# Broadcasts of variance rows in front of the large loads, and unread TensorE multiplications in norms and at the start of a cross attention

## What was changed

Three things are changed.

1. In the first cross attention the queue issues the broadcasts of a quarter's variance rows earlier. Before, the loads of a quarter step stood ahead of both broadcasts. Now in steps 0 and 3 both broadcasts stand ahead of the loads, and in steps 1 and 2 one of them does.
2. A helper multiplies the identity by constants, into a PSUM bank that nothing reads. One such matmul with 256 columns stands before every item of TensorE's first three steps there.
3. In six norms TensorE does 2, 3 or 5 such matmuls with 512 columns after the averaging matmuls. Three stages get a bank of their own for that. In the feed-forward, where the bank is one that had been read, TensorE waits for that read.

```diff
+def keep_busy(nc, S, bank, times, width=HALF):
+    for _ in range(times):
+        nc.tensor.matmul(bank[:, 0:width], block_of(S, "ident"), S.const[:, 0:width], start=True, stop=True)

 def norm_stage(...):
                 nc.tensor.matmul(var[0:feats, h, :], mean, half(square, h),
                                  start=True, stop=True).then_inc(var_ready, 1)
+            if warm is not None:
+                keep_busy(nc, S, *warm)

 # first cross attention, SyncE
                 for k in range(GROUPS):
                     if k:
                         store_deviations(sp, k)
-                    later_loads(nc, S, dram, sp, k)
                     sp.wait_ge(cap_out, 16 * (k + 1))
-                    for m in (2 * k, 2 * k + 1):
-                        ... (the body is now broadcast(m))
+                    broadcast(2 * k)
+                    if 0 < k < GROUPS - 1:
+                        later_loads(nc, S, dram, sp, k)
+                    broadcast(2 * k + 1)
+                    if k in (0, GROUPS - 1):
+                        later_loads(nc, S, dram, sp, k)

 # first cross attention, TensorE
                     for step, i in turn:
+                        if n < 3:
+                            keep_busy(nc, S, r_ps, 1, HALF // 2)

 # norms, by stage
-            norm_stage(nc, S, "n1", ..., ready=added)
+            norm_stage(nc, S, "n1", ..., ready=added, warm=(o_ps[:, 0, :], 3))
+            norm_stage(nc, S, "n2", ..., warm=(idle_ps, 5))
+            norm_stage(nc, S, "n3", ..., warm=(lt_ps[:, 1, :], 3))
+            norm_stage(nc, S, "n4", ..., warm=(idle_ps, 5))
+            norm_stage(nc, S, "r4m", ..., warm=(idle_ps, 3))
+            norm_stage(nc, S, "n5", ..., warm=(y_ps, 2))

 # feed-forward, TensorE
+                    if n == UNITS:
+                        pe.wait_ge(turn_saved, NH2)
```

More of the change, by code:

```diff
@@ L125, in later_loads @@
         sp.dma_start(S.wd[:, 0:4 * 2048], dram["wd"][:, 0:4 * 2048]).then_inc(S.wd_in, 16)
+def keep_busy(nc, S, bank, times, width=HALF):
+    for _ in range(times):
+        nc.tensor.matmul(bank[:, 0:width], block_of(S, "ident"), S.const[:, 0:width], start=True, stop=True)
 def norm_stage(nc, S, name, src, dst, eps, feats=D, centre=None, mean=None, gain=None, shift=None,
-               tables=False, before=None, within=None, ready=None, banks=None, scale=1.0, twice=None, scratch=None):
+               tables=False, before=None, within=None, ready=None, banks=None, scale=1.0, twice=None, scratch=None, warm=None):
     with ExitStack() as own:
@@ L531, in _, with broadcast @@
             def _(sp):
+                def broadcast(m):
+                    if m >= 2:
+                        sp.wait_ge(clip_ready, 2 * m - 2)
+                    for j in range(2):
+                        first = 4 * m + j
+                        rows = dram["caps"].rearrange("(b c) s -> b (c s)", c=NKC)[slice(first, first + 3, 2), 0:SC]
+                        sp.dma_start(cap[64 * j:64 * j + 64, 2 * (m % 2):2 * (m % 2) + 2, :],
+                                     rows.partition_broadcast(64)).then_inc(cap_in[m % 2], 16)
                 for k in range(GROUPS):
@@ L774, in cross_stage @@
             norm_stage(nc, S, "n1", S.xT, S.xn, 1e-5, centre=C("c128"), mean=C("j128"),
-                       within=(inner, block), ready=added)
+                       within=(inner, block), ready=added, warm=(o_ps[:, 0, :], 3))
 def diff_stage(nc, S, dram):
@@ L1094, in diff_stage @@
             x_ps = inner.enter_context(nc.psum_tensor("d1c_x", [128, NH2, HALF], F32))
+            idle_ps = inner.enter_context(nc.psum_tensor("d1c_idle", [128, HALF], F32))
             x_ready, added = sem("x"), sem("added")
@@ L1113, in diff_stage @@
             norm_stage(nc, S, "n2", S.xT, S.xn, 1e-5, centre=C("c128"), mean=C("j128"),
-                       within=(inner, block), ready=added, twice=(S.h, C("ffn_w"), 1.0 + 1e-6, 1e-11))
+                       within=(inner, block), ready=added, twice=(S.h, C("ffn_w"), 1.0 + 1e-6, 1e-11), warm=(idle_ps, 5))
 class Chain:
@@ L1343, in ffn_stage @@
             norm_stage(nc, S, "n3", S.xT, S.xn, 1e-5, centre=C("c128"), mean=C("j128"), tables=True,
-                       within=(inner, block), ready=added, banks=(g_ps, u_ps))
+                       within=(inner, block), ready=added, banks=(g_ps, u_ps), warm=(lt_ps[:, 1, :], 3))
 def context_stage(nc, S):
@@ L1503, in context_stage @@
             y_ps = inner.enter_context(nc.psum_tensor("x3c_y", [128, NH2, HALF], F32))
+            idle_ps = inner.enter_context(nc.psum_tensor("x3c_idle", [128, HALF], F32))
             y_ready, added = sem("y"), sem("added")
@@ L1522, in context_stage @@
             norm_stage(nc, S, "n4", S.xT, S.xn, 1e-5, centre=C("c128"), mean=C("j128"),
-                       within=(inner, block), ready=added, twice=(S.h, C("norm1"), 1.0 + 1e-6, 1e-11))
+                       within=(inner, block), ready=added, twice=(S.h, C("norm1"), 1.0 + 1e-6, 1e-11), warm=(idle_ps, 5))
 def delta_stage(nc, S, dram):
@@ L1759, in delta_stage @@
             c_ps = inner.enter_context(nc.psum_tensor("r4c_c", [128, HALF], F32))
+            idle_ps = inner.enter_context(nc.psum_tensor("r4c_idle", [128, HALF], F32))
             y_ready, x1_ready, c_ready, c_saved = sem("y"), sem("x1r"), sem("c"), sem("cs")
@@ L1782, in _ @@
                 nc.vector.tensor_copy(S.rb1c[:, :], c_ps[0:64, 64:65]).then_inc(c_saved, 1)
-            norm_stage(nc, S, "r4m", x1, h1, 1e-6, mean=C("j128"), gain=C("norm2"), within=(inner, block), ready=x1_ready)
+            norm_stage(nc, S, "r4m", x1, h1, 1e-6, mean=C("j128"), gain=C("norm2"), within=(inner, block), ready=x1_ready, warm=(idle_ps, 3))
         with ExitStack() as inner:
@@ L1933, in experts_stage @@
             x_ready = norm_stage(nc, S, "n5", S.xT, S.xn, 1e-5, centre=C("c128"), mean=C("j128"), tables=True,
-                                 within=(inner, block), banks=(s_ps[0], s_ps[1]))
+                                 within=(inner, block), banks=(s_ps[0], s_ps[1]), warm=(y_ps, 2))
             @block.tensor
```

## The computation

```python
def layernorm(x):                       # between the sublayers
    m = mean(x, -1); v = var(x, -1)
    return (x - m) / sqrt(v + 1e-5)

# sublayer 1: cross attention of x to the context, 2 heads of 64
kx = layernorm(ctx) * ln_x_g + ln_x_b   # (32, 257, 96)
k, v = split(kx @ Wkv.T)                # keys of the context
q = rmsnorm(layernorm(x) @ Wq.T)        # norm of q and k by head
k = rmsnorm(k)                          # sqrt(mean(k*k)), clipped from below
p = softmax(q @ k.T * 64**-0.5 + mask)  # 32 queries, 257 + 32 keys
x = x + (p @ v) @ Wo.T + bo
# then: layernorm; differential attention, 8 heads of 2 x 128
# layernorm; gated feed-forward, 8 experts with hidden size 352, top 2
# layernorm; cross attention; layernorm; delta rule with its own norm and feed-forward
# layernorm; 8 attention experts with top 2
```

## Where the time went without the edit

| | |
|---|---|
| median of the 3 runs | 756.1 us (751.11 to 1040.26) |
| the profiled execution | 744.55 us, span 742.5 us |
| mean granted TensorE clock over the span | 0.927 |
| TensorE (PE) busy | 643.6 us, 87% |
| VectorE (DVE) busy | 444.6 us, 60% |
| ScalarE (ACT) busy | 326.7 us, 44% |
| GpSimd (POOL) busy | 111.7 us, 15% |
| DMA | 33.84 MB, mean 46 GB/s |

### Its profile

One profiled execution on the slowest core, in us unless ns is written; L12 is line 12 of the kernel. 1 busy time (PEld: TensorE's weight loads), 2 busy tenths in 40 slices (PEclk: granted clock), 3 DMA queues, 4 the chain that ended last, 5 costly groups with the idle time before them and its releaser, 6 DMA issues. The chain is left out here.

```text
span 742.5 us, 15569 instructions
## 1 busy us (share of the span) xinstructions
PE 643.6 (87%) x6065; PEld 369.2 (50%) x6065; DVE 444.6 (60%) x1073; ACT 326.7 (44%) x787; POOL 111.7 (15%) x221
## 2 busy tenths in 40 slices
PE   6879969788999768999999686597879999999996
PEld 2335535475767544444443342595335555555552
DVE  2647734336656424466566435754377888988993
ACT  3536633324555552322221326003464666666652
POOL 1211101002222111100000000480021212212210
PEclk9859977999999997999999998799998999999997
DMA  6754340130000000431100000003000010011000
GB/s 185 177 125 136 106 173 1 38 127 1 1 1 1 0 1 0 167 106 35 50 1 0 1 1 1 0 1 115 0 15 19 28 31 24 27 31 36 27 17 15
DMA packets 12874, 33.84 MB, mean 46 GB/s; under 512 B 3321, under 2 KB 6649, under 8 KB 11649
## 3 DMA queue, kind: packets, MB, share of 16 engines
q1 hardware_dynamic: 11618, 28.63, 12.9%
q0 software_dynamic: 1184, 4.23, 1.6%
HBM read 28.29 MB, written 0.59 MB: 39 GB/s over the span
## 5 line engine op out<-in xcount | busy, mean ns | idle before, releaser
L1910 POOL COPY vblk<-e5d_v 32x128 f32<-32x128 f32 x128 | 37.0, 289 | 180.6 <-ACT e5d_v L2163 128.4
L1281 ACT ACTIVATE f2b_sil<-f2b_g_ps 128x512 f32<-128x512 f32 x44 | 26.3, 597 | 80.2 <-PE f2b_u_ps L1259 80.2
L1326 DVE TENSOR_TENSOR f2b_hid<-f2b_sil,f2b_u_ps 128x512 f32<-128x512 f32 x44 | 30.1, 686 | 43.8 <-ACT f2b_sil L1281 43.7
L2198 ACT ACTIVATE e5d_p<-e5d_p 128x512 f32<-128x512 f32 x64 | 40.2, 628 | 19.9 <-DVE e5d_p L2218 19.8
L2214 DVE TENSOR_REDUCE e5d_nmax<-e5d_s_ps 128x16 f32<-128x512 f32 x64 | 44.2, 691 | 7.0 <-PE e5d_s_ps L2091 4.7
L1258 PE MATMUL f2b_g_ps<-h,wd 128*128 128x512 f32 x88 | 46.7, 613 | 1.1 <-DVE f2b_hid L1326 1.1
L1259 PE MATMUL f2b_u_ps<-h,wd 128*128 128x512 f32 x88 | 45.8, 603 | 0.0
L1273 PE MATMUL f2b_y_ps<-f2b_hid,wd 128*128 128x512 f32 x88 | 44.2, 597 | 1.7 <-DVE f2b_hid L1334 1.7
L2218 DVE TENSOR_TENSOR e5d_p<-e5d_s_ps,e5d_nmax 128x512 f32<-128x512 f32 x64 | 44.2, 691 | 2.2
L2091 PE MATMUL e5d_s_ps<-kblk,e5d_qt 64*32 64x256 f32 x1024 | 43.0, 392 | 1.2 <-DVE e5d_t_p L1169 1.2
L2124 PEld LDWEIGHTS e5d_t_o_ps<-vblk,e5d_pt 128*32 128x32 f32 x2048 | 23.1, 112 | 39.1 <-issue 30.0
(11 more groups left out here) (436 smaller groups left out, 1298.4 us busy)
## 6 DMA issues: line engine op xcount, KB each, us to landing
wd<-in_ffn SPq DMA_DIRECT2D x11, 384.0 KB, 5.6
wd<-in_wd SPq DMA_DIRECT2D x1, 4096.0 KB, 15.0
f2b_gate_bc<-gates POOLq DMA_DIRECT2D x8, 512.0 KB, 3.9
kblk<-e5d_kt SPq DMA_DIRECT2D x120, 32.0 KB, 1.9
ytm<-in_y_tm SPq DMA_DIRECT2D x4, 873.0 KB, 7.3
yT<-in_y_t SPq DMA_DIRECT2D x4, 771.0 KB, 10.6
w<-in_qkvo SPq DMA_DIRECT2D x1, 2060.0 KB, 7.6
c_cap<-caps SPq DMA_DIRECT2D x16, 128.5 KB, 8.9
```

The lines of the kernel that those rows point to most:

```text
L1910: return engine(to, v_sb[b * NQ:(b + 1) * NQ, u % 2, :, j * NQ:(j + 1) * NQ] .rearrange("p t (g d) -> p t g d", g=4))
L2198: nc.scalar.activation(p[:, n % 2, :, :], p[:, n % 2, :, :], ACT.Exp, scale=DHS ** -0.5).then_inc(e_ready, 1)
```

## On the chip

New time over old: 0.954, so faster.

The changed kernel took 719.05 us (median of 4 runs, 717.66 to 738.23), beside 754.34 us before in the same comparison: a ratio of 0.954 with a 95% interval of 0.9485 to 0.9595. The profiled executions went from a span of 742.5 to one of 717.1 us, 25.4 us less, and the mean granted clock from 0.927 to 0.963. The medians are over all runs; the ratios and their intervals leave out each kernel's slow runs, those over 1.5% above its fastest, which here are 1040.26 us before and 738.23 us after. Busy time hardly moved: TensorE 644.7 us after 643.6 with 62 more matmul records, VectorE 444.1 after 444.6.

A forecast was written before the change was run, and what follows sets the result against it. The prediction took TensorE to bound the kernel (busy 643.6 of 742.5 us); 15 us at the late stall, 3 at the start and 8 in the norms made 26, so 756.1 - 26 = 730 us, range 717 to 743 us.

The forecast's parts named there:

- the late stall: Late in the first cross attention: broadcasts ahead of the 4 MB load remove idle time and half clock, 15 us.
- The start of the cross attention: First steps: 2.84 us idle goes, ten matmuls cost 10 us but may bring the clock's rise forward; net 3 us gained.
- The norms: Unread matmuls in the norms' idle times keep the clock from falling to 0.50; 8 us gained net.
- terms of 5, 3 and 2 us, less 1: Norms: 5 and 3 us half clock after them, 2 us shorter drops, less 1 us where matmuls outlast the norm.
- The way to the other side: Unread matmuls do not raise the clock, the late clock drop happens anyway, only the 7 us stall is saved: 762 us.
- the first term: Late stall of the first cross attention: idle time and half clock both go, 15 us.
- the second: Start of the first cross attention's steps: net 3 us gained, anything from 5 lost to 8 gained.
- the third: Norms: unread matmuls in the idle times hold the clock up, 8 us in the sum.

The follow-up runs named there:

- The second comparison: The changed kernel run again without an edit, against the kernel before: 727.56 us beside 749.28, ratio 0.9631.
- the one that differs from it only later on: The kernel before with only the last quarter's broadcasts put ahead of the 4 MB weight load: 750.97 us beside 748.78.

## Afterwards

### Why the prediction was right

It forecast 730 us, 717 to 743 us, and a gain of over 2%; 719.05 us was measured, a ratio of 0.954 with an interval of 0.9485 to 0.9595. The main cause is that the variance rows no longer queue behind the big loads: with the old order put back and everything else of the change kept, the first cross attention ended at 134.0 us instead of 113.3, and the kernel took 743.1 us instead of 727.6 on the same chip. The order alone does not make the result. By the ratios to the kernel before, the new order without any unread matmul gave 0.9867, all unread matmuls with the old order 0.9895, and both together 0.954 and, measured again, 0.9631: each by itself is worth 1.1 to 1.3%, the two together 3.7 to 4.6%. Of the 25.4 us between the two profiles, 13.9 lie at the late stall, 6.0 ahead of it and 5.5 behind the cross attention.

**The late stall, forecast at 15 us, was worth 13.9.** The prediction read a wait of 7.97 us of VectorE on a broadcast behind a 4 MB load, 6.9 us of idle TensorE, and half clock for about 16 us of work behind it. From the moment at which the last quarter's deviations are turned to the end of the steps the kernel before took 48.6 us, and it took 34.7 us in all six profiled executions in which the last broadcasts go ahead of the load, whatever else the kernels had; the one with the unread matmuls and the old order took 46.7. So idle time and clock both came back as read, the idle time with 6.9 us and the clock with 7.0 where 8 were put. The Trainium skill (DMA: Bandwidth & Descriptors, "Queues, rings and completion order") has each DMA engine consume the descriptors of a ring in order; the broadcasts' median time to landing, 8.9 us in the old order and 3.2 us in the new one, agrees.

**The start of the cross attention, forecast at 3 us, was worth 6.0 in the two profiles.** This is the term that was mis-sized. The prediction had the ten unread matmuls before the cross attention's first items all run at half clock, 10 us, and could not say when the clock would rise. It rose at 36.5 us, after four of them, so the ten cost about 4 x 0.86 + 6 x 0.53 = 6.6 us, and the steps from there to 57 us, which had run at 0.50, ran at full clock; the 2.84 us that TensorE had waited for the first broadcast went as forecast. An estimate from these rows: of the 20.5 us up to 57 TensorE was busy 16.7, which at full clock saves 8.4; with the 3.8 us of idle time and less the 6.6 for the ten that makes 5.6. The prediction also held that the ten pay once the rise comes 10 us earlier. By the same working that saves only about 5 us, and a cost of 10 us needs about 20. Without the ten, with the same new order, the clock rose at 62 us in one kernel and 76 us in another, and the last quarter was turned at 84.3 and 90.5 us instead of 78.6: in these executions the ten are worth 5.7 to 11.9 us. The whole times don't confirm as much. With only the ten taken away the ratio was 0.9643 (0.9524 to 0.9762), beside 0.954 and 0.9631 with them, so their average worth stays open.

**A link was missed that made the order worth more.** The prediction put the gain of the order and that of the matmuls side by side. They hang together: with the matmuls and the old order, the faster start ran into a broadcast issued behind the last quarter of the context and the remaining weights, a wait that grew from 0.48 to 4.75 us, the clock fell again, and the steps ended at 134.0 us, no earlier than the 133.15 us of the kernel before.

**The norms, forecast at 8 us net, were worth about that.** (The prediction's terms of 5, 3 and 2 us, less 1, make 9; it says 8 to 9 before that last 1 and enters 8.) Taking their matmuls away lengthened the span by 7.5 us (724.6 against 717.1), and the clock was down at 0.50 and 0.52 after the second and fourth norm again; the ratio went to 0.9785 (0.9687 to 0.9882). Over all kernels, with the second cross attention put at its undisturbed length (27.2 us without the norms' matmuls, 25.6 with them), the rest of the span is 609.4 to 612.4 us without them and 600.2 to 604.2 us with them. Between the two profiles of before and after only 5.5 us show. Short drops of the clock lie elsewhere in each of them (0.57 at 248 to 252 us before; 0.60 at 244 to 248 us, in the stage of the second norm, now), and how the remaining 2 to 3 us divide among such drops was not settled.

**The way to the other side did not come.** It needed unread matmuls that do not raise the clock; in all four profiled executions that had them at the start, the clock rose before 37 us. The 762 us given for it don't come from its terms either: 756.1 + 10 + 6 x 2 - 7 is 771 us with all six norms and 763 with two.

**What the sum could not see.** In the profiles the sum was 26 us forecast and 25.4 measured, and that it is so close is partly luck: the first term came out 1 us smaller, the second 3 us larger and the third 2.5 us smaller; the measured ratio of 0.954 is worth 35 us of 754. The second comparison gave 0.9631, or 28 us. Stretches at half clock come and go from one execution to the next, with the same code: the kernel before ran with a mean clock of 0.905 to 0.938, the changed one with 0.927 to 0.967. The profile of before, at 744.55 us, stood at the low end of that kernel's times, and the forecast subtracted what it read there from the median. So 719.05 us lies near the lower end of the range, 11 us under the 730. How far the change makes such stretches rarer, beyond the ones named, stays open; when the changed kernel was run again, its profiled execution lost 9 us to one in the second cross attention.

### What to carry to other kernels

A small transfer that the next step waits for belongs in front of a large load on the same queue; the price of having it behind is the wait and then the half clock after it, here 6.9 us of idle TensorE and 7 us more. Unread matmuls paid in the norms, where TensorE waits anyway; at the start of a long stretch at half clock they brought the rise forward each time, with a gain that the whole times leave open. First remove the waits that the faster engine will run into. When two kernels are compared by one profile each, cut the span at fixed instructions: 34.7 us came out six times, while the spans around it moved by 30 us.

### What was not expected of the hardware

A busy TensorE was no sign of a full clock. In three kernels without the ten matmuls the clock stayed at 0.50 from 32 us to 62, 76 and 80 us, with TensorE busy 4.00 of 4 us in most stretches; the second cross attention stayed there for some 30 us in three executions, busy 3.57 of 4 us in most stretches. With the unread matmuls between the real ones it rose before 37 us in four executions of four. Why the one stream brought the rise and the other didn't is not shown. The Trainium skill (TensorE: Matmul & The Clock Gate, "Part 1: The HAM clock gate") says that the throttled state is the default and that activity releases it; the rise behind the unread matmuls agrees, while the stretches at 4.00 of 4 us busy stayed at 0.50 for tens of microseconds all the same. When the rise comes without them varied by 23 us for the same code: 57 us in the kernel before and 80 us in the one that differs from it only later on, and likewise 62 and 76 us in the two with the new order.
